# Nine of 25 table lots between sorting steps, entry loads in two pieces, and two smaller moves in a graph kernel

**Trace summary.** How to read it: one execution, slowest core, us unless ns; L and a number is a source line. 1 busy time by engine, 2 the same in 40 slices (tenths; PEclk the granted TensorE clock), 3 DMA queues, 4 the chain that set the end, 5 groups by cost and what they waited for, 6 DMA issues and landing times. The chain is left out here.

```text
span 5579.6 us, 102626 instructions
## 1 busy us (share of the span) xinstructions
PE 3021.6 (54%) x23525; PEld 2376.2 (43%) x23525; DVE 4062.0 (73%) x14407; ACT 1351.9 (24%) x4964; POOL 3363.5 (60%) x3535
## 2 busy tenths in 40 slices
PE   4411102566665656566666676656666565656562
PEld 1211102445554545454544445444455444545451
DVE  8599996767676767777776657677767677776777
ACT  3333222121212222121212342212122221212125
POOL 0000004777777777777777267777777777777770
PEclk9955555777677767777777667777767777777775
DMA  2000002222222222222222432222222222222223
GB/s 65 0 0 0 0 0 68 55 54 55 54 55 54 55 54 54 55 51 54 54 55 54 80 79 55 54 54 54 55 54 54 54 53 55 51 58 51 55 50 70
DMA packets 260830, 276.45 MB, mean 50 GB/s; under 512 B 166797, under 2 KB 175213, under 8 KB 260454
## 3 DMA queue, kind: packets, MB, share of 16 engines
q0 software_dynamic: 112640, 115.57, 10.7%
q1 hardware_dynamic: 147814, 157.55, 9.4%
HBM read 256.78 MB, written 16.09 MB: 49 GB/s over the span
## 5 line engine op out<-in xcount | busy, mean ns | idle before, releaser
L721 POOL DMA_INDIRECT G<-rows,ixs x3448 | 3281.4, 952 | 1072.4 <-issue 1017.6
L891 DVE SCALAR_TENSOR_TENSOR acc<-acc,aS,psY 65x128 f32 x3520 | 1206.3, 343 | 818.4 <-PE psY L785 556.7
L736 PE MATMUL psX<-PT,oht 128*128 x3532 | 942.6, 267 | 1195.3 <-DVE logit L850 1050.1
L785 PE MATMUL psY<-G,wr 128*65 128x128 f32 x7040 | 1310.0, 318 | 174.2 <-DVE acc L891 149.7
L850 DVE CUSTOM_DVE_ANT_0 junk<-psX,G 128x192 f32<-128x192 f32 x3520 | 1157.7, 346 | 232.8 <-DMA G<-rows,ixs 190.2
L736 PEld LDWEIGHTS psX<-PT,oht 128*128 128x128 bf16 x3532 | 409.8, 116 | 1477.1 <-issue 1461.5
L785 PEld LDWEIGHTS psY<-G,wr 128*65 128x65 f32 x7040 | 914.8, 166 | 265.3 <-issue 227.0
L739 PE MATMUL psX<-v2lo,oht 128*128 128x128 bf16 x3532 | 951.6, 269 | 0.0
L738 PE MATMUL psX<-v,oht 128*128 128x128 bf16 x3532 | 949.9, 269 | 0.0
L737 PE MATMUL psX<-PTlo,oht 128*128 x3532 | 930.9, 264 | 0.1
L814 ACT ACTIVATE wr<-G,wS 128x64 f32<-128x64 f32 x3520 | 862.9, 334 | 0.0
(11 more groups left out here) (176 smaller groups left out, 2481.6 us busy)
## 6 DMA issues: line engine op xcount, KB each, us to landing
tb<-types_lin SPq DMA_DIRECT2D x222, 512.0 KB
G<-rows,ixs POOLq DMA_INDIRECT x3520, 2.4
G<-rows SPq DMA_DIRECT2D x28, 224.0 KB, 4.7
res<-rows SPq DMA_DIRECT2D x28, 224.0 KB, 4.8
mt<-marks_d SPq DMA_DIRECT2D x110, 48.1 KB
rows<-G SPq DMA_DIRECT2D x2, 1568.0 KB, 12.4
rows<-G SPq DMA_DIRECT2D x14, 224.0 KB, 3.2
rows<-res SPq DMA_DIRECT2D x14, 224.0 KB, 4.2
```

Of the source, the lines that this page charges most:

```text
L721: nc.gpsimd.indirect_dma_start(G[:, p, u, L:L + D], None, tab[hop], bass.IndirectOffsetOnAxis(ap=ixs[:, p, u:u + 1], axis=0)).then_inc(gat ...
L736: nc.tensor.matmul(x[:, 0:L], piece, PT[:, bass.ds(first, L)], start=True, stop=False)
L785: nc.tensor.matmul(psY[:, v % 8, :], wr[:, v // 16, v % 16, :], G[:, pq, v, 0:L], start=True, stop=True).then_inc(y_ok, 1)
L891: nc.vector.scalar_tensor_tensor(spot, spot, aS[:, pq, v:v + 1], psY[:, v % 8, :], ALU.mult, ALU.add).then_inc(acc_ok, 1)
```

**Timings so far.**

- median of 3 runs: 5572.1 us (5568.55 to 5572.51)
- profiled execution: 5581.3 us, span 5579.6 us
- engine busy, share of the span: VectorE 73%, GpSimd 60%, TensorE 54%, ScalarE 24%

**Task.**

```python
a_input = concat([emb[head], emb[tail]])
e = leaky_relu(sum(a_input @ W * rel_e, -1), 0.2)
alpha = softmax of e over the edges of one head
emb = segment_sum(emb[tail] * alpha, head) + emb
emb = emb / norm(emb);  res = 0.5 * res + emb     # after each of 2 hops
return layernorm(x + res)
```

**Change tried.** Lots 0 to 15 (`QA`) stay ahead of the passes. The 36 stages of lots 16 to 24 (`LATER`) are run by ScalarE, one behind each whole setting aside (`keep_whole`), as long as there are any. TensorE runs them before its passes: ahead of pass n as many as ScalarE will have come to (`ahead[n]`) and one more. By this count no stage comes before pass 1 on ScalarE, and TensorE issues the last before pass 12.

Each edge list is loaded as 112 and 13 partitions; the keys wait for src alone (`heads_in`), the payload for the other two. The first indices are made behind `take(0)`, ahead of the types. `EARLY[1]` is 40.

```diff
-        EARLY = [24, 48]
+        EARLY = [24, 40]
...
+            QA = 16
+            LATER = [(q, k) for q in range(QA, QB) for k in range(4)]
+            ahead, staged = [0], 0
+            for level in range(8, 19):
+                staged += max(0, level - 15)
+                ahead.append(staged)
+                staged += max(0, min(level, 14) - 7 - 2)
+                ahead.append(staged)
+                staged += 5 if level < 14 or level == 18 else 6
+            ahead = ahead[1:] + [staged]
...
-                sp.dma_start(hraw[0:RP, 0:RC], src.rearrange("(p c) -> p c", c=RC)).then_inc(edges, 16)
-                sp.dma_start(traw[0:RP, 0:RC], dst.rearrange("(p c) -> p c", c=RC)).then_inc(edges, 16)
-                sp.dma_start(yraw[0:RP, 0:RC], etype.rearrange("(p c) -> p c", c=RC)).then_inc(edges, 16)
+                for raw_t, given, there in ((hraw, src, heads_in), (traw, dst, edges), (yraw, etype, edges)):
+                    rows = given.rearrange("(p c) -> p c", c=RC)
+                    for p0, p1 in ((0, 112), (112, RP)):
+                        sp.dma_start(raw_t[p0:p1, 0:RC], rows[p0:p1, :]).then_inc(there, 16)
...
-                for q in range(QB):
...
+                for q in range(QA):
+                    for k in range(4):
+                        lot(q, k)
                 pe.wait_ge(prep, 1)
+                later = 0
                 for n in range(PASSES):
+                    while later < min(ahead[n] + 1, len(LATER)):
+                        lot(*LATER[later])
+                        later += 1
...
-                dve.wait_ge(edges, 48)
+                dve.wait_ge(heads_in, 32)
                 k0 = keys[0][:, :, :].rearrange("p c b -> p (c b)").bitcast(u16)
                 nc.vector.tensor_scalar(k0, hraw[:, :], float(N), float(KOFF), ALU.min, ALU.add)
+                dve.wait_ge(edges, 64)
...
+                take(0)
+                at.link(nc.vector.tensor_copy(ixt[:, :], payO[:, 0, 0:2 * CG]))
+                nc.vector.tensor_scalar(ixs[:, :, :].rearrange("l p u -> l (p u)"), ixt[:, :], T.bit_length() - 1, None, ALU.logical_shift_right).then_inc(ix_ok, 2)
                 at.link(nc.vector.tensor_copy(typi[:, :].rearrange("p (b c) -> p b c", c=L), payT))
...
-                for h in range(2):
-                    take(h)
-                at.link(nc.vector.tensor_copy(ixt[:, :], payO[:, 0, 0:2 * CG]))
-                nc.vector.tensor_scalar(ixs[:, :, :].rearrange("l p u -> l (p u)"), ixt[:, :], T.bit_length() - 1, None, ALU.logical_shift_right).then_inc(ix_ok, 2)
+                take(1)
...
+                def keep_whole(pairs):
+                    keep(pairs)
+                    if done["later"] < len(LATER):
+                        lot(*LATER[done["later"]])
+                    done["later"] += 1
```

More of the change, by code:

```diff
@@ L155, in gnn_kernel @@
             psP = pb(s0, "psP", [L, 4 * L])
+            heads_in = sem("heads_in")
             fill, const, edges, wloads, xloads, prep, zrow = (sem(n) for n in ("fill", "const", "edges", "wloads", "xloads", "prep", "zrow"))
@@ L165, in gnn_kernel @@
             QB = -(-NB // 4)
+            QA = 16
[8 more added lines that the diff above has]
+            ahead = ahead[1:] + [staged]
+            assert len(ahead) == PASSES and ahead[-1] >= len(LATER)
             PASS_BUF, turns = [], 0
@@ L274, in _, with part @@
                 pe.wait_ge(prepb, 1)
[L276 to L282, removed]
+                def part(n, w, k):
+                    if k == 0:
+                        pe.wait_ge(pt_hi, n + 1)
+                        nc.tensor.matmul(psP[:, 0:w], lessb[:, :], v2[:, 0:w] if n == 0 else PT[:, (n - 1) * 4 * L:(n - 1) * 4 * L + w],
+                                         start=False, stop=True, skip_group_check=True).then_inc(pt_mm, 1)
+                    else:
+                        pe.wait_ge(pt_mid, n + 1)
+                        nc.tensor.matmul(psP[0:T, 0:w], lessb[0:T, 0:T], mid0[:, 0:w], start=False, stop=True, skip_group_check=True).then_inc(pt_mm, 1)
@@ L283, in _, with lot @@
                 pe.wait_ge(w_ev, 2)
                 nc.tensor.matmul(psP[:, 0:D], wT[:, 2:4, :].rearrange("k a t -> k (a t)"), wT[:, 0, :], start=True, stop=True).then_inc(pt_mm, 1)
-                parts(0, D)
+                part(0, D, 0)
+                part(0, D, 1)
                 pe.wait_ge(xloads, 48)
-                for q in range(QB):
+                def lot(q, k):
                     n = min(4, NB - 4 * q)
[L289 to L297, removed]
+                    if k == 0:
+                        if q:
+                            pe.wait_ge(pt_ev, q)
+                        for b in range(n):
+                            last = nc.tensor.transpose(psE[0:D, b * L:(b + 1) * L], rows_of(4 * q + b, 4 * q + b + 1)[:, 0, :], ident[:, :])
+                        last.then_inc(pt_tr, 1)
+                    elif k == 1:
+                        pe.wait_ge(pt_ev, q + 1)
+                        pe.wait_ge(pt_out, q + 1)
+                        nc.tensor.matmul(psP[:, 0:n * L], wqp[:, :, :].rearrange("d a t -> d (a t)"), eT[:, 0:n * L], start=True, stop=True).then_inc(pt_mm, 1)
+                    else:
+                        part(q + 1, n * L, k - 2)
@@ L476, in _ @@
                 payT = pay[:, :, :].rearrange("p c b -> p b c")
-                at.link(nc.vector.tensor_scalar(heads[:, :, :], kT.bitcast(u16), float(-KOFF), None, ALU.add))
+                last = nc.vector.tensor_scalar(heads[:, :, :], kT.bitcast(u16), float(-KOFF), None, ALU.add)
+                at.link(last)
+                take(0)
+                at.link(nc.vector.tensor_copy(ixt[:, :], payO[:, 0, 0:2 * CG]))
+                nc.vector.tensor_scalar(ixs[:, :, :].rearrange("l p u -> l (p u)"), ixt[:, :], T.bit_length() - 1, None, ALU.logical_shift_right).then_inc(ix_ok, 2)
                 at.link(nc.vector.tensor_copy(typi[:, :].rearrange("p (b c) -> p b c", c=L), payT))
@@ L515, in _ @@
                 nc.scalar.copy(wqp[:, 1, :], psP[0:D, 0:T]).then_inc(w_ev, 1)
[L517 to L524, removed]
@@ L525, in _, with part @@
-                act.wait_ge(prepb, 1)
[L526 to L532, removed]
+                def part(n, hi, lo, w, k):
+                    act.wait_ge(pt_mm, 3 * n + k + 1)
+                    if k == 0:
+                        nc.scalar.copy(hi, psP[:, 0:w]).then_inc(pt_hi, 1)
+                    elif k == 1:
+                        nc.scalar.copy(mid0[:, 0:w], psP[0:T, 0:w])
+                        nc.scalar.copy(hi[T:2 * T], psP[T:2 * T, 0:w]).then_inc(pt_mid, 1)
+                    else:
+                        nc.scalar.copy(lo, psP[0:T, 0:w]).then_inc(pt_out, 1)
@@ new lines, in lot @@
+                def lot(q, k):
+                    n = min(4, NB - 4 * q)
+                    if k == 0:
+                        act.wait_ge(pt_tr, q + 1)
+                        nc.scalar.copy(eT[:, 0:n * L], psE[:, 0:n * L]).then_inc(pt_ev, 1)
+                    else:
+                        part(q + 1, PT[:, 4 * q * L:(4 * q + n) * L], PTlo[0:T, 4 * q * L:(4 * q + n) * L], n * L, k - 1)
+                act.wait_ge(prepb, 1)
+                for k in range(3):
+                    part(0, v2[:, 0:D], v2lo[0:T, 0:D], D, k)
@@ L534, in passed @@
+                for q in range(QA):
+                    for k in range(4):
+                        lot(q, k)
+                done = {"passes": 0, "steps": 0, "later": 0}
                 def passed():
                     n = done["passes"]
+                    assert done["later"] == ahead[n]
                     end = n == PASSES - 1
@@ L565, in keep_low @@
                         else:
-                            keep([low_bit(bit, 0, TOP)])
+                            keep_whole([low_bit(bit, 0, TOP)])
                 for level in range(8, 19):
@@ L570, in _ @@
                         for bit in range(level - 15, 0, -1):
-                            keep(top_bit(bit)[0])
+                            keep_whole(top_bit(bit)[0])
                         for b0, b1 in HALF:
```

**Outcome.** New time over old: 0.9871, so faster.

The kernel after takes 5498.57 us (median of 4 runs, 5497.38 to 5500.06), the one before 5570.95 us in the same comparison (5568.55 to 5572.51): ratio 0.9871, 95% interval 0.9859 to 0.9882, 72.4 us less. The forecast was 5501.2 us, range 5492 to 5520. The profiled execution after took 5498.74 us, span 5497.0. The two spans differ by 82.6 us and not by 72.4, since executions of one kernel scatter by about 10 us, mostly in the two hops' gathers and the step between them (of the kernel after, executions of 5497.9 and 5507.5 us stand side by side in one comparison). So I compare stretches of the traces, and medians across kernels.

A forecast was written before the change was run, and what follows sets the result against it. Hops were taken to last as long as their gathers, so time is won only by starting them earlier. Off the median, 5572.1 - 70.9 (68.8 first pass, 2.1 first indices, other terms nothing) = 5501.2 us; range 5492 to 5520.

The forecast's parts named there:

- Lots and first pass: Before the first transposing pass: sixteen lots ahead and earlier loads start pass 0 at 144.5 us, 68.8 us gained.
- the 24.8 us of engine work: Entry, 6 to 43 us: work of sixteen busy DMA engines; spread evenly from 7 us, it would end at 31.8.
- VectorE as the limit: Ahead of pass 0: VectorE hands its first half over at 142.1 us, or 143.2 with the late landing.
- the two bounds of the term, 58.5 and 71.2: Gain in us at pass 0: 58.5 if embeddings land no sooner, 71.2 if VectorE is the limit.
- Entry split: Entry: lists loaded as 112 + 13 rows spread over more DMA engines, so lots start near 32.9 us, 10.3 sooner.
- The first rival: Entry: the embeddings come no sooner despite the split; gain 58.5 + 2.1 us, time 5511.5 us; chance 0.15.
- Stages in the ordering steps: Ordering steps, pass 1 to 11: thirty-six lot stages fit ScalarE's 2.86 us idle time, costing nothing.
- The second rival: Stages show in the ordering steps: ScalarE's part costs 27 us (5528), chance 0.10; fully, 62 us (5563), chance 0.03.
- First indices: End of sorting: indices ready 3.9 us earlier, worth 2.1 us at the end of early gathers; bounds 0 and 3.9.
- Forty early gathers: Before hop 1: block closes no sooner, eight later gathers hide in the 13.5 us wait; cost nothing, gain up to 1.4.
- Slower gathers: Hops: the gathers' period rises; from 0.021 us on 1.247 the gain is gone, at 0.03 time is 5605; chance 0.02.

The follow-up runs named there:

- the entry alone: Kernel before with only the edge lists loaded in two pieces each, the keys waiting for the heads alone: 5559.96 us, ratio 0.9983.
- 15 and 7 lots: Changed kernel with 15 or 7 lots ahead of the first pass in place of 16: 5503.07 us and 5495.8 us.
- the one alone: Kernel before with only the first indices made ahead of the types: 5566.54 us, ratio 0.9994, the interval holding no change.
- after with 48: Changed kernel with 48 early gathers ahead of hop 1 again, in place of 40: 5498.95 us, ratio 0.9872.
- 32: Changed kernel with 32 early gathers ahead of hop 1 in place of 40: 5501.58 us, ratio 0.9875.
- lots alone: Kernel before with only the nine lots moved behind ordering steps; lists, indices and 48 early gathers as before: 5510.99 us, ratio 0.9896.

**Why the prediction was right, step by step.**

**Lots and first pass: right, 1.3 us too good.** Forecast 144.5, measured 145.76. The 111.6 us from first lot to pass came as 111.46. The start was the miss: 34.30 for 32.9 (33.92 with the entry alone). Mis-sized was the 24.8 us of engine work, which I took to stay the same when spread. The windows of after, up to the first lot and near its end:

```profile
6.00:34.00 28.00, 2.12 (x9) 1.29 (x9) 23.74 (x49) 1.57 (x8) 0.71 (x5) 1.00 1.02 207
30.00:32.00 2.00, 0.00 (x0) 0.00 (x0) 2.00 (x3) 0.00 (x0) 0.00 (x0) 1.00 1.14 217
```

The bytes are the same (28 x 207 GB/s, before 37 x 157: 5.8 MB), but they took 28 x 1.02 = 28.6 us of sixteen engines. A busy engine moved less beside others: 316 GB/s at a share of 1.11 with lists alone, where five engines' 133 at 0.32 would make 461. The payload's 19.25 us fits: the lists landed at the lower of my two rates. So the engines, busy nearly throughout until 32 us, held the embeddings; what slows each of them is not shown. Other pieces of the same rows brought nothing. VectorE as the limit was forecast at 142.1, 143.2 with the lists late, and shown with 15 and 7 lots: 143.86 and 143.57. So the two bounds of the term, 58.5 and 71.2, measured 57.3 (without the entry part) and 69.7 (with 7 lots).

**Entry split: right.** The DMA share with the lists alone under way was 1.11, where it was 0.32. The first rival, embeddings no sooner, fell with 33.92 and 34.30. The Trainium skill, "DMA: Bandwidth & Descriptors", in the section on why a DMA increments its semaphore by 16, lets a copy use the largest number of engines up to 16 that divides its outer size. That 112 rows take all of them the trace bears out; for the 13 no run shows the engines singly.

**Stages in the ordering steps: right, at nothing.** From pass 0 to the heads instruction 668.60 us became 668.69; twice the number of stages gave 668.75. This holds at the lower clock: the granted clock is 0.57 over the first steps (below) and 0.50, the 1.2 GHz level, from 178 to 181 us, where the product took 2.07 us too (start 178.59). The second rival is refuted for 36 stages and for 72.

**First indices: mechanism right, size about right.** 2.1 us forecast, 2.69 measured in after, 1.27 alone, by how the slowed gathers fall. Of the nine traces with this part, seven have 43.89 to 44.05 us from the heads instruction to hop 0, the one alone 45.31, and after with 48 has 46.59, no gain at all. There one gather lasted 6.47 us, while VectorE went through three whole instructions:

```profile
824.18 6.47 POOL L118 DMA_INDIRECT G<-rows,ixs  x1 [0.30 <-issue]
```

Of 3.9 us, part is lost as forecast, because the gathers that start sooner are slow ones, 2.20 us each beside 1.25. The Trainium skill, "SBUF — State Buffer", says in its part on the shared port pair that some VectorE modes lock GpSimd out for a whole instruction. At its strictest nothing would have been gained; the traces show slowed gathers, and a gain all the same in eight of nine. What held the gather of 6.47 us is not shown.

**Forty early gathers: the step that failed, and small.** I wrote that the block closes no sooner with 40, as ScalarE ends later than GpSimd, and let at most 1.4 us stand as a gain. It was 2.0. The runs show two different distances from an engine's end to hop 1: with 48 gathers the first behind the block comes 4.85 us after GpSimd's last one ended, in every trace with 48, although ScalarE's table work ended between 2.8 and 21.2 us ahead of the hop. With 40 and 32 it comes 0.90 us after ScalarE's end. The traces name the cause: each engine ends a block with an instruction called DRAIN, which the timeline leaves out. The DRAINs at the line where this block ends, of before and then of after (count; shortest, middle and longest in ns; first and last start; the longest of each is the one at the end of this block):

```profile
L901 POOLq DRAIN  x2: 53/9510/18967, 3257.1 to 5475.6; - x2
L901 ACTq DRAIN  x2: 237/583/929, 3273.2 to 5574.6; - x2
```

```profile
L949 POOLq DRAIN  x2: 53/9162/18272, 3170.7 to 5393.4; - x2
L949 ACTq DRAIN  x2: 237/583/929, 3196.7 to 5492.0; - x2
```

In before GpSimd's DRAIN ends at 3276.07 us, 3.97 after its last gather, and ScalarE's at 3274.08; in after GpSimd's ends at 3188.93 and ScalarE's at 3197.64. Either time the hop's first gather follows the later one by 0.9 us. So GpSimd closed the block of before, although its last gather ended ahead of ScalarE's last copy: I had compared the ends of the work and not of the DRAINs. What GpSimd's DRAIN waits for is not shown; it ends 2.87 us after the last of 32 gathers, 3.32 after 40 and 3.97 after 48. The other half of the step held: the eight gathers more hide in the long wait, forecast to shrink to 3.5 us and found at 3.73, and 32 shows the price without that cover.

**Slower gathers: refuted.** A mean of 950 ns beside 952.

So the close hit is in part luck: 1.3 us lost at the start stand against 2.0 and 0.6 won above forecast, which leaves 1.3 of the 1.5 us by which 72.4 exceeds 70.9. Another 1.15 us of the 2.6 between forecast and time come from the median of before, 5572.1 when I took the gain off it and 5570.95 here.

**What to carry to other kernels.**

When an engine's program holds a batch of independent work ahead of what another engine waits for, deal the batch out stage by stage into the waits that come later; a look at the idle time ahead of each recurring instruction, here 2.86 us for stages of 1.2, tells whether it is free. Find both limits of the point that is freed (here TensorE's lots and VectorE's own entry at 143.5), for moving one alone stops at the other. Which engine closes a block is read from the ends of the engines' DRAINs, and checked by the distance to the next start over several versions; the ends of their last work can mislead.

**What was not expected of the hardware.**

Between the hops TensorE makes the same table at two speeds. The windows of before, late in that work, and of lots alone, early and late in it, each of 10 us (busy PE, PEld, DVE, ACT, POOL; granted clock; DMA share; GB/s):

```profile
3240.00:3250.00 10.00, 9.78 (x26) 3.75 (x24) 0.00 (x0) 6.09 (x7) 7.56 (x9) 0.50 0.14 26
```

```profile
3135.00:3145.00 10.00, 8.18 (x23) 3.79 (x23) 6.54 (x17) 8.09 (x13) 0.00 (x0) 0.50 0.40 86
...
3175.00:3185.00 10.00, 7.90 (x33) 3.34 (x32) 0.00 (x0) 9.36 (x12) 7.56 (x9) 1.00 0.13 27
```

In before the granted clock stayed at 0.50, the 1.2 GHz level, although TensorE was busy 9.78 of 10 us. In lots alone it stood at 0.50 too while TensorE was busy 8.18, and then rose to 1.00, the 2.4 GHz level; ScalarE's table work ended 21.24 us ahead of hop 1 and not 2.90. What raised it is open. With 48 gathers nothing is won by it, since GpSimd closes the block. With 40 it is worth something: in the run with 7 lots ahead the clock showed 0.58 and 0.76 for 20 us, and hop 1 started 60.51 us after its first early gather, not 64.33. That is the part of this kernel's lead that its edit does not explain.

The granted clock also says little of some instructions. The windows of after early on and in the ordering steps:

```profile
130.00:150.00 20.00, 14.22 (x49) 7.30 (x49) 16.46 (x30) 9.32 (x15) 0.00 (x0) 1.00 0.00 1
170.00:240.00 70.00, 21.96 (x100) 14.37 (x101) 64.52 (x115) 28.08 (x39) 0.00 (x0) 0.57 0.00 0
```

A lot's four transposes take 1.06 us at 144.91 and 1.06 at 211.40, the product 2.07 us in the earlier trace rows and 2.07 at 178.59; the clock was 1.00 from 144 to 146, and 0.50 from 178 to 181 and from 211 to 213. The ends of matmuls in a trace are modelled, but ScalarE's wait agrees: in before its copy of a pass's transposed keys starts 1.11 us after the start of the transposes at 213.31 (clock 1.00), and 1.11 us after that at 848.43 (0.50).
